# Expert tiles one step later, a third pair of score banks in some steps, and matmuls in 32-column strips

### What does this kernel compute?

```python
xn = layernorm(x)
# attention
q, k, v = split(xn @ W_qkv + b_qkv)                  # 16 heads, 8 dimensions each
scores = q @ k.T / sqrt(8) + rel_bias[clip(i - j + 128, 0, 256)]
attn = (softmax(scores) @ v) @ W_out + b_out
# experts
topv, topi = top_k(xn @ Wg.T, 2)
w = softmax(topv)
h = silu(xn @ W1[e].T + b1[e]) * (xn @ W2[e].T + b2[e])   # 256 wide
ffn = sum over the 2 experts e of a token: w[e] * (h @ W3[e].T + b3[e])
out = x + attn + ffn
```

### What was edited?

The tiles run in steps 17 to 57 instead of 16 to 56, still without 37 and 45. In steps 7 to 10, 12 to 16 and 60 to 63 a third pair of banks, 5 and 6, takes scores too: `score_pairs` gives each head the pair whose last use lies furthest back. The third output projection moves from bank 6 to bank 4, with waits to match. The rows of the last two quarters of tokens are read back and added first (`Y_ORDER`). The late values are saved by ScalarE inside the step, ahead of the third head's exponential. The value projections, the tiles' biases and the output projections are computed as four matmuls of 32 output partitions each, side by side in the array's columns, instead of one of 128.

```diff
--- before.py
+++ after.py
@@ -82,17 +82,19 @@
 BIASES = GV + D
 ETILES = (TOK * TOPK + EXPERTS * (P - 1)) // P
 DRAIN = 2
-TILE_STEPS = [s for s in range(16, 57) if s not in (37, 45)]
+TILE_STEPS = [s for s in range(17, 58) if s not in (37, 45)]
 TURN = {(NHG, 3): 0, (NHG, 4): 1, (ITERS - 1, 6): 2}
 PROJECT = {(NHG, 5): 0, (NHG + 1, 5): 1, (ITERS - 1, 7): 2}
 ADD = {(NHG, 5): 0, (NHG + 1, 5): 1}
 SCATTER = {5: [(0, 0, 8), (0, 8, 9)], 6: [(0, 9, 12)], 7: [(0, 12, 15)], 8: [(0, 15, 16), (1, 0, 3)], 9: [(1, 3, 5)],
            10: [(1, 5, 8), (1, 8, 9)], 11: [(1, 9, 12)], 12: [(1, 12, 16)]}
+Y_ORDER = [*range(NCH - HALVES, NCH), *range(NCH - HALVES)]
 V_GROUP = PAIRS
 BIAS_STEPS = 13, 14
 RING = 4
 X_SLOTS = -(-ETILES // RING) * RING
 XCOLS = D + 2
+WIDE_STEPS = [7, 8, 9, 10, 12, 13, 14, 15, 16, 60, 61, 62, 63]
 GROUP = 4
 METAS = 3 * GROUP
 W3S = 2 * RING
@@ -100,7 +102,7 @@
 CHUNK_STEPS = [it * GROUPS + g for it, g in PROJECT]
 
 assert GROUPS % RING == 0 and HALVES == 2
-assert len(TILE_STEPS) == ETILES and TILE_STEPS[-1] + DRAIN < ITERS * GROUPS - PAIRS - 1
+assert len(TILE_STEPS) == ETILES and TILE_STEPS[-1] + DRAIN < ITERS * GROUPS - PAIRS
 
 
 def far_is_delta(j, c):
@@ -132,6 +134,33 @@
 
 NEAR_BANKS = sum(near_bank(g, b) for g in range(GROUPS) for b in range(2)) * HG
 NEAR_GROUPS = [g for g in range(GROUPS) if near_parts(g // PAIRS, g % PAIRS)]
+
+
+def score_pairs():
+
+    pairs, last, used = [], [None] * 3, []
+    for n in range(ITERS * GROUPS * HG):
+        free = range(3) if n // HG in WIDE_STEPS else range(2)
+        pair = min(free, key=lambda p: -1 if last[p] is None else last[p])
+        pairs.append(pair)
+        used.append(last[pair])
+        last[pair] = n
+    return pairs, used, last[2]
+
+
+PAIR_BANKS = 0, 2, 5
+PAIR_OF, USED_BY, LAST_WIDE = score_pairs()
+
+
+def score_bank(it, g, h):
+
+    return PAIR_BANKS[PAIR_OF[(it * GROUPS + g) * HG + h]]
+
+
+def wide_until(it, g):
+
+    s = it * GROUPS + g
+    return max([n for n in range(s * HG) if PAIR_OF[n] == 2], default=None)
 
 
 def tile_of(it, g, lag=0):
@@ -276,7 +305,7 @@
         TILE_BANK, GV_BANK = 5, 6
         SUM_BANK, WARM_BANKS, LOGIT_BANKS = 4, (3, 7), (7, 5)
         RANK_BANK, V_BANKS = 5, (5, 6)
-        PROJ_BANKS = 6, 6, 6, 5, 6
+        PROJ_BANKS = 6, 6, 4, 5, 6
 
         ps_y, ps_b12 = ps[:, TILE_BANK, P:2 * P], ps[:, TILE_BANK, 0:GV // P * ETILES]
 
@@ -533,13 +562,13 @@
 
                     for r in range(RING):
                         sp.wait_ge(y_stored[r], 16 * ((ETILES - 1 - r) // RING + 1))
-                    for n in range(NCH):
+                    for n in Y_ORDER:
                         for k in range(TOPK):
                             sp.dma_start(y_back[:, k, CT * n:CT * (n + 1), :], y_view[k, :, CT * n:CT * (n + 1), :]).then_inc(y_loaded[n], 16)
             ends = [CT * n for n in range(NCH)] + [TILES - CT + CT * (piece + 1) // LAST_PARTS for piece in range(LAST_PARTS)]
             for n in range(len(ends) - 1):
                 if n < HALVES:
-                    sp.wait_ge(y_added, n + 1)
+                    sp.wait_ge(y_added, Y_ORDER.index(n) + 1)
                 sp.wait_ge(out_ready, n + 1)
                 sp.dma_start(out_view[:, ends[n]:ends[n + 1], :], x_sb[:, ends[n]:ends[n + 1], :]).then_inc(out_stored, 16)
             sp.wait_ge(out_stored, 16 * (len(ends) - 1))
@@ -665,7 +694,7 @@
                     pool.wait_ge(out_ready, n + 1)
                 pool.wait_ge(y_loaded[n], 16 * TOPK)
                 pool.tensor_tensor(xs, xs, y_back[:, 0, CT * n:CT * (n + 1), :], ALU.add).then_inc(first_added, 1)
-                pool.wait_ge(first_added, n + 1)
+                pool.wait_ge(first_added, Y_ORDER.index(n) + 1)
                 pool.tensor_tensor(xs, xs, y_back[:, 1, CT * n:CT * (n + 1), :], ALU.add).then_inc(y_added, 1)
 
             def normalise(it, c):
@@ -801,6 +830,9 @@
                 for h in range(HG):
                     n = it * BANKS + (g * HG + h) * 2
                     p = probs[:, (g % 2) * HG + h, :]
+                    bank = score_bank(it, g, h)
+                    if h == 2 and it == 0 and g in (V_GROUP + 1, V_GROUP + 2):
+                        save_v(HALVES + g - V_GROUP - 1, V_BANKS[g - V_GROUP - 1])
                     if g in NEAR_GROUPS:
 
                         for j2 in range(2):
@@ -808,11 +840,11 @@
                                 act.wait_ge(near_added, it * NEAR_BANKS + near_before(g, h, j2) + 1)
                             else:
                                 act.wait_ge(scores_ready, n + j2 + 1)
-                            act.activation(p[:, j2 * CHUNK:(j2 + 1) * CHUNK], ps[:, 2 * (h % 2) + j2, :], ACT.Exp,
+                            act.activation(p[:, j2 * CHUNK:(j2 + 1) * CHUNK], ps[:, bank + j2, :], ACT.Exp,
                                            scale=QSCALE).then_inc(probs_ready, 1)
                     else:
                         act.wait_ge(scores_ready, n + 2)
-                        act.activation(p, ps[:, 2 * (h % 2):2 * (h % 2) + 2, :].rearrange("p b t -> p (b t)"), ACT.Exp,
+                        act.activation(p, ps[:, bank:bank + 2, :].rearrange("p b t -> p (b t)"), ACT.Exp,
                                        scale=QSCALE).then_inc(probs_ready, 2)
                 if m is not None:
                     act.wait_ge(gv_saved, m + 1)
@@ -824,8 +856,6 @@
 
                     act.wait_ge(wdiff_ready, 1)
                     act.activation(etop[:], tmp_s[:], ACT.Exp).then_inc(wexp_ready, 1)
-                if g in (V_GROUP + 1, V_GROUP + 2):
-                    save_v(HALVES + g - V_GROUP - 1, V_BANKS[g - V_GROUP - 1])
             for s in range(GROUPS, ITERS * GROUPS):
                 step(s // GROUPS, s % GROUPS)
 
@@ -1078,7 +1108,7 @@
                 for j2 in range(2):
                     if near_bank(g, j2):
                         dve.wait_ge(scores_ready, it * BANKS + (g * HG + h) * 2 + j2 + 1)
-                        add_near((it % NHG) * HG + h, c, jp, 2 * (h % 2), j2).then_inc(near_added, 1)
+                        add_near((it % NHG) * HG + h, c, jp, score_bank(it, g, h), j2).then_inc(near_added, 1)
 
             def save_pv(it, c):
 
@@ -1146,7 +1176,7 @@
                 if k < HALVES:
                     dve.wait_ge(xb_ready, k + 1)
                 else:
-                    dve.wait_ge(y_added, k + 1)
+                    dve.wait_ge(y_added, Y_ORDER.index(k) + 1)
                 xs = x_sb[:, CT * k + piece * n:CT * k + (piece + 1) * n, :]
                 dve.tensor_tensor(xs, ps[:, PROJ_BANKS[k + piece], 0:n * D].rearrange("p (t d) -> p t d", d=D), xs,
                                   ALU.add).then_inc(out_ready, 1)
@@ -1257,7 +1287,9 @@
 
                 for t in range(CT):
                     at = n * CHUNK + t * P
-                    last = mm(ps[:, bank, t * D:(t + 1) * D], xnT_back[:, at:at + P], wqkv_sb[:, 2 * D:3 * D], start=True, stop=True)
+                    for strip in range(0, P, 32):
+                        last = mm(ps[strip:strip + 32, bank, t * D:(t + 1) * D], xnT_back[:, at + strip:at + strip + 32],
+                                  wqkv_sb[:, 2 * D:3 * D], start=True, stop=True, tile_position=(0, strip))
                 last.then_inc(v_ready, 1)
 
             pe.wait_ge(ld_consts, 16)
@@ -1352,8 +1384,11 @@
 
                 pe.wait_ge(hot_ready, 1)
                 pe.wait_ge(ld_b123, 16)
+                pe.wait_ge(probs_ready, wide_until(1, PAIRS - 1) * 2 + 2)
                 for f in range(GV // P):
-                    last = mm(ps_b12[:, f * ETILES:(f + 1) * ETILES], b123_sb[:, f * P:(f + 1) * P], tile_hot[0:EXPERTS, 1, :], start=True, stop=True)
+                    for strip in range(0, P, 32):
+                        last = mm(ps_b12[strip:strip + 32, f * ETILES:(f + 1) * ETILES], b123_sb[:, f * P + strip:f * P + strip + 32],
+                                  tile_hot[0:EXPERTS, 1, :], start=True, stop=True, tile_position=(0, strip))
                 last.then_inc(b12_ready, 1)
 
             def expert_in(m):
@@ -1361,6 +1396,8 @@
                 r = m % RING
                 pe.wait_ge(tile_turned, m + 1)
                 pe.wait_ge(w12_loaded[r], 16 * (m // RING + 1))
+                if m == 0:
+                    pe.wait_ge(probs_ready, wide_until(PAIRS, 0) * 2 + 2)
                 if m >= 1:
 
                     pe.wait_ge(gv_saved, m)
@@ -1394,25 +1431,34 @@
 
                 if k + piece >= 1:
 
-                    pe.wait_ge(out_ready, {1: 1, 2: 2, 3: 2, 4: 3}[k + piece])
+                    pe.wait_ge(out_ready, 2 if k > HALVES - 1 else 1)
                 if k < HALVES:
                     pe.wait_ge(gv_saved, TILE_STEPS.index(CHUNK_STEPS[k] - 1) + 1)
                 if k == HALVES:
-                    pe.wait_ge(gv_saved, ETILES)
-                if k > HALVES:
-                    pe.wait_ge(y_saved, ETILES)
+                    pe.wait_ge(pv_saved, ITERS * HALVES - 1)
```

(24 more changed lines are left out.)

### Where does the old version spend its time?

The page is one execution under the profiler, slowest core; times in us unless marked ns, Lnnn a source line. Parts: engine busy times, 40 slices in busy tenths (PEclk is TensorE's granted clock), DMA queues, the critical chain, the costliest instruction groups (busy, mean ns, idle before and its releaser), DMA issues.

```text
span 345.7 us, 13410 instructions
## 1 busy us (share of the span) xinstructions
PE 327.1 (95%) x5363; PEld 166.9 (48%) x5363; DVE 236.4 (68%) x655; ACT 297.4 (86%) x530; POOL 205.2 (59%) x271
## 2 busy tenths in 40 slices
PE   5888999999997999999999999999999999999995
PEld 5557423322322455555555555455555555543233
DVE  7998767686086835995389836994379835992383
ACT  1867798899896998999899998999989998999980
POOL 8446901777781476767667674477636675671920
PEclk9999999999999999999999999999999999999999
DMA  6495999741284555638465643646335634133702
GB/s 173 86 272 134 266 185 240 222 125 53 78 223 86 108 160 118 185 99 194 115 164 152 151 130 95 147 143 172 99 109 139 178 91 134 46 83 105 216 2 61
DMA packets 71594, 47.86 MB, mean 138 GB/s; under 512 B 31238, under 2 KB 65350, under 8 KB 71515
## 3 DMA queue, kind: packets, MB, share of 16 engines
q1 hardware_dynamic: 68347, 41.65, 48.1%
q0 software_dynamic: 2272, 4.69, 4.1%
q10 hardware_dynamic: 912, 0.66, 0.9%
HBM read 35.19 MB, written 11.98 MB: 136 GB/s over the span
## 4 chain that ended last, share of the span: by engine, by line
PE 57%; POOL 10%; DVE 9%; ACT 7%; SPq 6%; DMA 6%; issue 5%; ACTq 0%; POOLq 0%
PE ps L1429 20%; PE ps L1345 20%; PE ps L1373 10%; POOL xslot_dram L652 9%; ACT probs L811 5%; PE ps L1386 5%; DMA xslot_dram<-free_rows 4%; DVE ps L986 3%; DVE xn_row L874 2%; SPq L405 2%; ACT probs L815 1%; SPq L459 1%; PE ps L1407 1%; DMA xslot_dram<-xn_row,slot 1%; DVE st L852 1%
## 5 line engine op out<-in xcount | busy, mean ns | idle before, releaser
L811 ACT ACTIVATE probs<-ps 128x512 f32<-128x512 f32 x384 | 201.1, 611 | 20.3 <-DVE ps L986 15.1
L1429 PE MATMUL ps<-q_aug,k_aug 128*32 128x512 bf16 x2048 | 159.2, 381 | 5.4 <-ACT probs L815 0.8
L1345 PE MATMUL ps<-probs,v_aug 128*32 128x512 f32 x1024 | 131.9, 592 | 0.7 <-ACT probs L811 0.7
L1429 PEld LDWEIGHTS ps<-q_aug,k_aug 128*32 128x32 bf16 x2048 | 50.4, 95 | 120.0 <-ACT probs L811 79.7
L986 DVE SCALAR_TENSOR_TENSOR ps<-ps,ndelta,toep 128x256 f32<-128x256 f32 (+2 forms) x160 | 74.3, 514 | 38.4 <-PE ps L1429 37.2
L986 DVE SCALAR_TENSOR_TENSOR ps<-ps,toep 128x384 f32<-128x384 f32 (+2 forms) x160 | 64.6, 452 | 20.2 <-PE ps L1429 19.3
L815 ACT ACTIVATE probs<-ps 128x1024 f32<-128x1024 f32 x64 | 63.2, 1028 | 6.9 <-PE ps L1429 6.7
L684 POOL TENSOR_TENSOR gated<-gv_sb 128x256 f32<-128x256 f32 x39 | 28.4, 729 | 53.4 <-DVE gv_sb L1122 52.9
L658 POOL DMA_INDIRECT y_dram<-ytok,meta x39 | 39.1, 1004 | 15.1 <-DVE ytok L1133 9.6
L652 POOL DMA_INDIRECT xslot_dram<-xn_row,slot x32 | 31.2, 975 | 25.1 <-DMA xslot_dram<-free_rows 15.0
L1373 PE MATMUL ps<-room,w_ring 128*32 128x128 f32 x1248 | 40.9, 273 | 1.8 <-DVE room L1113 1.8
(11 more groups left out here) (143 smaller groups left out, 223.4 us busy)
## 6 DMA issues: line engine op xcount, KB each, us to landing
w_ring<-in_w_t SPq DMA_DIRECT2D x39, 256.0 KB, 3.5
w_ring<-in_w_t SPq DMA_DIRECT2D x39, 128.0 KB, 3.2
q_aug<-parts_dram SPq DMA_DIRECT2D x144, 32.0 KB
k_aug<-parts_dram SPq DMA_DIRECT2D x48, 96.0 KB
toep<-ext_dram SPq DMA_DIRECT2D x4, 768.0 KB, 11.7
parts_dram<-room SPq DMA_DIRECT2D x8, 384.0 KB, 3.9
xslot_dram<-free_rows SPq DMA_DIRECT2D x4, 650.0 KB, 12.5
room<-xslot_dram SPq DMA_DIRECT2D x36, 64.0 KB
```

The lines of the kernel that those rows point to most:

```text
L811: act.activation(p[:, j2 * CHUNK:(j2 + 1) * CHUNK], ps[:, 2 * (h % 2) + j2, :], ACT.Exp, scale=QSCALE).then_inc(probs_ready, 1)
L1345: last = mm(ps[32 * h:32 * h + VROW, PV_BANKS[c], :], v_aug[:, b * BLOCKS + j, at:at + VROW], probs[:, (g % 2) * HG + h, j2 * CHUNK:(j2 + ...
L1429: last = mm(ps[strip:strip + 32, 2 * (h % 2) + j2, :], k_aug[:, h, j * P + strip:j * P + strip + 32], q_aug[:, h, c * CHUNK:(c + 1) * CHUN ...
```

### What were the times without the change?

| | before |
|---|---|
| time, median of 3 | 348.38 us (347.66 to 348.88) |
| profiled execution | 347.52 us, span 345.7 us |
| TensorE busy | 327.1 us (95%) |
| ScalarE busy | 297.4 us (86%) |
| VectorE busy | 236.4 us (68%) |
| GpSimd busy | 205.2 us (59%) |
| granted TensorE clock | 1.0 in all slices |
| chain that ended last | TensorE 57%, GpSimd 10%, VectorE 9%, ScalarE 7% |

### What happened to the run time?

Run time stayed within half a per cent, down by 0.39%.

The changed kernel takes 346.42 us (median of 20 executions, 344.35 to 348.97) against 347.70 us before (median of 20, 346.71 to 349.56). The ratio is 0.9961 with a 95% interval of 0.9945 to 0.9978: faster by 0.4%, which lies inside the forecast range of 344.9 to 349.0. The profiled execution has a span of 344.7 us; before it was 345.7 us.

A forecast was written before the change was run, and what follows sets the result against it. TensorE's expert products were taken to set the pace from step 17, ScalarE's exponentials before step 16 and after 57. Of 4.1 us early gain some 3 are lost; 1.3 us off 348.4 gives 347.1 us, range 344.9 to 349.0.

The forecast's parts named there:

- The chain behind the last tile: Store, reload, eight additions, normalising: normalising ends at 331.3 us, VectorE stalls, the heads' transpose in step 62 starts only 0.5 us earlier.
- early gain: Work after the last tile comes 4.1 us earlier in its own step; some 3 us of this are lost at the end.
- The stall ahead of the tiles: ScalarE's wait behind VectorE's transpose for the tokens vanishes with tiles one step later, transpose near 111.5 us: 2.6 us.
- The third pair in steps 7 to 16: Of ScalarE's other 2.2 us of waits for VectorE ahead of the tiles, the third pair may save about half, 1.1 us.
- The strips: The two projections between the tiles, in strips at 0.87 us instead of 1.09 whole-width, save 0.4 us together.
- The last steps: Sooner output of the last tile, scores of step 63 ready ahead and the last projection in strips add perhaps 0.8 us.
- The bad case: Third pair saves nothing, late chain stretches by a microsecond: heads' transpose 1.6 us later, about 349.5 us; slower by over 0.3%: 0.10.

### Why was the prediction right, and where one of its steps failed?

**Main cause.** The shift of the tiles puts one step of attention ahead of the first tile and takes it from behind the last one. Ahead it wins 3.2 us in the profile. Behind, it runs into the order of GpSimd's program: store of the last tile, reload, eight additions, and only then the normalising that VectorE needs in step 62. VectorE stood still for 3.32 us there, and the gain was gone. With the additions of two quarters moved behind the normalising the kernel took 341.94 us instead of 346.42; with the tiles back in steps 16 to 56, and step 16 out of the third pair's steps, it took 346.10 us, within the noise the same as with the shift; with both edits 345.61 us. What is left of the whole change is 1.3 us, and in the profile it is made up of 0.39 us by which VectorE's transpose of the heads starts earlier (331.45 against 331.84 us) and 0.6 us in what follows it (13.25 us to the end against 13.86). The forecast of 347.1 us lay 0.7 us above the 346.42 measured, and that is its starting point: it went from 348.4, the median of three executions, where 20 gave 347.70. The gain itself, 1.3 us, was met.

**The chain behind the last tile** was forecast to end its normalising at 331.3 us and to bring the transpose only 0.5 us forward. It ended at 331.42 us and brought 0.39. From the last tile's store to the first addition it took 320.48 - 314.14 = 6.34 us, exactly what it had taken before (319.62 - 313.28), and the additions with the normalising some 10.9 us in both. This step carried the forecast, and it was right. VectorE was forecast to be done with step 62 near 328.5 us and was at 328.14; the forecast's own 4.1 us of early gain would have put it at 331.84 - 4.1 = 327.7. The Trainium skill says in "PSUM — Partial Sum Buffer", section "Engine vs sequencer instructions": "ScalarE/VectorE/GpSimdE queues are strict FIFO." The trace agrees: scores of three of the last step's four heads were in PSUM by 330.4 us, and VectorE, which waited 3.32 us on the transpose ahead of them, took none of them up before 332.09; it then did all eight additions in 3.25 us without a gap.

**The stall ahead of the tiles** was forecast to vanish, for 2.6 us, since the tokens would be there before step 17. This step was wrong. VectorE waited 2.41 us for them in step 17 and ScalarE 2.34 us behind it. The term that was mis-sized is the third pair's worth ahead of the tiles. The forecast took half of ScalarE's other waits for it, 1.1 us, and so put VectorE at the first tile's transpose near 111.5 us, behind the tokens. With the pair taken out of steps 7 to 16 that transpose started at 112.77 us without a wait, close to the 112.6 that the forecast implies without its 1.1. With the pair VectorE stood there at 111.64 - 2.41 = 109.23 us: the pair was worth 3.5 us at this place (by the same reckoning 4.2 with only the additions moved, and 2.9 with the pair taken out of steps 60 to 63 alone). The first product with the values in step 16 says much the same, 105.17 us with the pair and 108.39 without, against 107.41 before the change. The tokens also landed 1.36 us later in this profile, at 111.61 us (110.25 before), which lengthened the wait but didn't make it: VectorE waited for them in all four variants that kept the pair ahead of the tiles, 2.04 and 0.90 us in the two with the tiles from step 17, and got them from 110.5 to 110.8 us. So step 17 came up to the arrival of the tokens, as step 16 had done before. Measured from that arrival little changed: the second tile's product followed it after 6.0 us, before after 5.8. In these profiles the tiles' start hangs on the scatter and not on a step, and the gain of the shift is the one step done before it, less the later tokens and those 0.3 us: 4.81 - 1.36 - 0.26 = 3.2 us, where the forecast had 2.6 + 1.1 = 3.7. That the two lie close is luck, as the forecast's 2.6 us of stall is not gone and its 1.1 us of the pair was not what arrived. In the profile of the kernel with only the additions moved, which is the same program up to there, the tokens landed at 110.58 us and this gain was 120.83 - 116.61 = 4.2 us.

**The third pair in steps 7 to 16** kept about what was forecast, for another reason. With it taken out there, the wait for the tokens vanished, the first tile's transpose came 1.13 us later, and the kernel took 347.62 us, 1.2 us more by the medians, which is not clear of the noise. The rest of its 3.5 us had been waited away at the tokens.

**The strips** were forecast at 0.2 us for each projection between the tiles. The whole-width projection of four tiles of 128 tokens took 1.09 us, in strips 0.87. From step 18 to step 56 the tiles' products are 183.36 us apart instead of 184.02: 0.66 us for two projections, where the forecast had 0.4. The step with the projection shrank from 5.14 to 4.81 us, so 0.1 us of it lies outside of the matmuls. No run takes the strips away alone.

**The last steps** were forecast to bring 0.8 us: a sooner output of the last tile, scores of step 63 ready ahead, the last projection in strips. From the heads' transpose to the end the kernel won 0.6 us. The scores ahead account for it: the eight additions of step 63 took 3.25 us where they had taken 4.54 with a gap of 0.98, and the last products with the values started 336.80 - 331.45 = 5.35 us behind the transpose instead of 337.84 - 331.84 = 6.00. With the third pair taken out of steps 60 to 63 the kernel took 347.60 us, 1.2 us more by the medians. In that profile the clock fell as well, so the 1.2 us are not the missing scores alone.

**The bad case** of the forecast, 349.5 us with a third pair that saves nothing and a late chain that is 1 us longer, doesn't add up as written: its own terms give a transpose 330.52 + 4.84 - 3.0 + 1.0 - 331.84 = 1.5 us later, and so 349.1 us with the 0.8 of the last steps and 349.9 without. It didn't arise.

**What the forecast left out** is the clock. In 13 of the changed kernel's 20 executions the mean granted clock was below 1.00, and they took 347.07 us on the mean; the seven at 1.00 took 345.56. Before, of 29 executions beside the variants, 14 were below 1.00 at 348.67 us on the mean and 15 at 1.00 at 347.13. With the wait for the normalising gone, all four executions lay between 341.79 and 342.11 us at 0.998 or more. With the tiles back in steps 16 to 56, three of twelve were at 1.00 and took 343.82 us on the mean, 1.7 us less than the seven of the changed kernel: at full clock the shift looks like a loss as long as the additions stay in front, but three executions are few. So the waits at the tokens and at the normalising may cost more than their length in many executions, and that may be why moving the additions brought 4.5 us and not the 3.3 of the wait. Three profiles of variants show such a loss, two at the tokens with the tiles from step 16 and one at the normalising without the third pair in steps 60 to 63: after 3.7 to 4.1 us without a matmul the granted clock fell to between 0.50 and 0.59. That the executions of the changed kernel below 1.00 lost theirs at these two places is only argued: its one profile stayed at 1.00, with TensorE idle for 1.14 us at the tokens and 1.94 us at the transpose of the heads.

### What carries over to other kernels?

When work moves to a later step, follow what stands behind its last piece in each engine's program, down to the next thing that another engine needs; here eight additions stood ahead of a 0.4 us normalising, with only 1.3 us to spare against a shift of 4.8 us. A stall at data that come from a chain of their own isn't taken away by starting a step later if the same change speeds up what leads there: place both against the time at which the data land. And a change that shows little may hold a large gain that one misplaced piece gives back: moving two quarters of the additions turned 1.3 us into 5.8. Before keeping a part of a change, take it out alone: without the shift the rest of this change took 346.10 us, no longer than the whole.

### What did the runs show of the hardware?

- The granted clock fell to half after TensorE had stood still for 3.73 us (0.50 from 334 to 338 us, with the third pair only in steps 7 to 16), 3.8 us (0.51 from 110 to 112 us, tiles from step 16 with the additions moved) and 4.13 us (0.59 from 110 to 112 us, tiles from step 16). It stayed at 1.00 after 1.78 us before the change and 1.94 us after it. In the windows at 0.50 a group of eight score matmuls took 1.11 us; at 1.00 it took 0.61. The Trainium skill, "TensorE: Matmul & The Clock Gate", section "Part 1: The HAM clock gate (the "warmup" mystery)", has two levels, 1.2 GHz when idle and 2.4 GHz when busy; the values of 0.50 and 1.00 agree with that.
- In the output projection between the tiles a float32 product of 128 x 128 by 128 columns, repeated four times, went from 1.09 to 0.87 us when each was cut into four strips of 32 outputs. The single matmul's time hardly changed (275 and 273 ns at the median), while a weight load fell from 192 to 110 ns.
